# Two mixture-of-experts stages: combine weights spread over the partitions by DMA from HBM instead of by matmuls with 0/1 weights

## Chip, cores and metric

One Trainium2 chip, 8 cores, each of which runs the same program on its own 16 of the 128 batch rows; nothing passes between cores. The metric is the device time of the slowest core in microseconds, lower is better.

## What is computed

Two transformer blocks on x of shape (128, 64, 128), float32: cross attention and a mixture of experts, twice. A core has 16 x 64 = 1024 tokens, 8 tiles of 128, which the expert stages take in two sets of 512. The parts that matter here:

```python
# expert stage 0: 32 experts of width 64 and a shared one, top 4 of 8 groups, then top 8 experts
combine = jnp.zeros((T, E), flat.dtype).at[jnp.arange(T)[:, None], topk_i].add(topk_w)
def body(acc, expert):
    wg, wu, wd, w = expert
    h = jax.nn.silu(flat @ wg.T) * (flat @ wu.T)
    return (acc + w[:, None] * (h @ wd.T), None)
# expert stage 1: 8 experts of width 512, top 2
h1 = jax.nn.gelu(jnp.einsum('bth,efh->btef', x, w1) + b1, approximate=False)
expert_outputs = jnp.einsum('btef,ehf->bteh', h1, w2) + b2
mixed_output = jnp.sum(topk_expert_outputs * topk_weights[..., None], axis=2)
```

## The kernel before

It is one program of four stages, one after the other, with a barrier of all engines between them: `attention_0`, `experts_0`, `attention_1`, `experts_1`. Every engine has its instructions written out in order; semaphores connect them. Float32 products are made of three matmuls on the parts hi and lo of both factors (hi x hi, hi x lo, lo x hi).

In the expert stages the hidden units lie on the 128 partitions and the 512 tokens of a set along the free axis. A weight of a token for an expert has therefore to stand in all partitions that the expert's hidden units take (64 in stage 0, two experts a step; 128 in stage 1, four steps an expert). Before, the [128 tokens, experts] weights are split by VectorE into three bf16 parts (`split_weights`), turned by PE (`turn_weights`), copied by ScalarE (`keep_weights`) to `weightsT`, and one bf16 matmul with a matrix of zeros and ones (`pick0`, `pick1`) puts them into the PSUM tile `spread`, once a step in stage 0, once in four steps in stage 1 (L901 and L1550, `spread_weights`).

A step g of `experts_0` (34 of them, 17 for each set; the 17th, the shared expert, has 64 rows and no weight): PE makes gate (3 matmuls), spreads the weights of step g-1, makes up (3), and makes the down products of step g-4 (3, L891 to L893). ScalarE: gated = silu(gate), L972. VectorE: raised = up x gated (L1029, "R" below), then for step g-1 hidden = spread x raised (L1011, "H"). ScalarE rounds it to hidden_hi (L962), GpSimd subtracts: hidden_lo (L949, "L"). Between these VectorE, PE and ScalarE do, in pieces put at given steps, the layer norm, the router and the choice of experts for the second set, and in the second half what the next stage needs.

A step q of `experts_1` (64, 32 for each set): PE makes up (3 matmuls, L1568 to L1570) and the down products of six steps before (L1541 to L1543); ScalarE gelu (L1613); VectorE hidden = spread x active (L1646, "H"); ScalarE hidden_hi (L1602) and GpSimd hidden_lo (L1517, "L") for three steps of four. Of each fourth step VectorE makes both parts itself, with a cast (L1649) and a subtraction (L1651). Four steps are one expert. The bias b2 enters as three bf16 matmuls with `weightsT` (L1536). SyncE only stores the output (L1507).

gate, up and spread have two PSUM banks each in stage 0, four for up and two for spread in stage 1. The waits for them:

```python
if g > 1:
    pe.wait_ge(hidden_ready, g - 1 if j >= 2 else g - 2)
pe.matmul(spread[:, j % 2, :], s.pick0[:, j, :], f0.weightsT[:, n, :], start=True, stop=True).then_inc(spread_mm, 1)
```

## Time and profile before

| | |
|---|---|
| median of 3 runs | 453.25 us (450.73 to 454.85) |
| profiled execution | span 450.7 us on its slowest core (core 3), the run of 450.73 us |
| spans of the 8 cores | 435.3 to 450.7 us |
| busy on core 3 | PE 394.1, VectorE (DVE) 309.6, ScalarE (ACT) 232.2, GpSimd (POOL) 192.2 us |
| first matmul of `experts_0`, of `experts_1` | 96.35 us, 334.68 us after the start |

The profile is one execution on the slowest core. PE is TensorE, SP is SyncE. A line "L1646" is a line of the program. Busy time counts what an engine executes; an instruction that is held up by another engine while it runs is busy too, with a longer duration. The releaser of a wait is the last event before its end. The runs of the table and the profile agree: the span is the whole time.

### The profile page before, as it was taken

To read this page: it belongs to the slowest core of one execution; us is meant where nothing else is said; L and a number is where in the kernel's file an instruction comes from. 1 tells how busy PE (TensorE), PEld (TensorE's weight loads), DVE (VectorE), ACT (ScalarE), POOL (GpSimd) and SP (SyncE) were. 2 spreads that over 40 slices of the span, in tenths; PEclk is the share of its full clock that TensorE was granted. 3 is DMA by queue.
4 is the path that set the end of the run, shared out by engine and by line. 5 is a ranking of instruction groups with operands and counts; after the bars stand their busy time and mean duration, and the time that the engine had idled before them with its cause. 6 is when DMAs were issued, how large, how long until landed. Compare 5 with 4: busy or idle time off the path is not lost. (4 is left out here: it accounts for less than half of the span.)

```text
span 450.7 us, 6189 instructions; the slowest of 8 cores (435.3 to 450.7 us)
## 1 busy us (share of the span) xinstructions
PE 394.1 (87%) x2144; PEld 310.3 (69%) x2144; DVE 309.6 (69%) x599; ACT 232.2 (52%) x398; POOL 192.2 (43%) x149
## 2 busy tenths in 40 slices
PE   2556887759999999998999999899889897999996
PEld 1445666536766667787789889779776674767774
DVE  2519578978587585565647737765868998767874
ACT  2453886614745445525712812722446565667662
POOL 2025253704545543311715504601805564666673
PEclk9969899669999999995858957976999899899999
DMA  6950111000000000020110210110000000000000
GB/s 169 198 178 16 45 60 60 1 1 0 2 1 1 1 0 2 0 95 0 48 47 1 55 41 0 47 48 1 0 2 0 0 2 1 0 1 23 1 1 23
DMA packets 5145, 13.21 MB, mean 29 GB/s; under 512 B 1641, under 2 KB 2306, under 8 KB 4858
## 3 DMA queue, kind: packets, MB, share of 16 engines
q1 hardware_dynamic: 3530, 8.56, 7.1%
q0 software_dynamic: 1152, 4.19, 3.0%
q8 instruction: 17, 0.28, 0.3%
q10 hardware_dynamic: 432, 0.07, 0.1%
q14 instruction: 14, 0.11, 0.1%
HBM read 12.29 MB, written 0.52 MB: 28 GB/s over the span
## 5 line engine op out<-in xcount | busy, mean ns | idle before, releaser
L1517 POOL TENSOR_TENSOR e_hidden_lo<-e_hidden,e_hidden_hi 128x512 fp32r<-128x512 f32 x48 | 65.3, 1368 | 53.6 <-ACT e_hidden_hi L1602 52.7
L949 POOL TENSOR_TENSOR e_hidden_lo<-e_hidden,e_hidden_hi 128x512 fp32r<-128x512 f32 x32 | 41.9, 1309 | 56.3 <-ACT e_hidden_hi L962 56.0
L1613 ACT ACTIVATE e_active<-e_up,b_sb 128x512 f32<-128x512 f32 x64 | 43.5, 685 | 19.6 <-PE e_up L1570 19.5
L1646 DVE TENSOR_TENSOR e_hidden<-e_spread,e_active 128x512 f32<-128x512 f32 x64 | 42.5, 688 | 14.9 <-ACT e_active L1613 11.3
L1166 POOL TENSOR_TENSOR a_probs<-a_probs,a_rden 128x512 f32<-128x512 f32 x16 | 17.2, 1098 | 72.4 <-DVE a_rden L1223 72.4
L1377 PEld LDWEIGHTS a_scores<-ctxT_sb,fa_g 128*128 128x128 f32 x256 | 44.1, 268 | 4.9 <-issue 4.9
L1377 PE MATMUL a_scores<-ctxT_sb,fa_g 128*128 128x64 f32 x256 | 46.8, 359 | 0.0
L1029 DVE TENSOR_TENSOR e_raised<-e_up,e_gated 128x512 f32<-128x512 f32 (+1 forms) x34 | 23.4, 688 | 24.8 <-PE e_up L876 18.1
L1602 ACT ACTIVATE e_hidden_hi<-e_hidden 128x512 fp32r<-128x512 f32 x48 | 29.9, 625 | 15.9 <-DVE e_hidden L1646 15.9
L972 ACT ACTIVATE e_gated<-e_gate 128x512 f32<-128x512 f32 (+1 forms) x34 | 20.1, 593 | 25.1 <-PE e_gate L876 25.1
L962 ACT ACTIVATE e_hidden_hi<-e_hidden 128x512 fp32r<-128x512 f32 x34 | 21.3, 628 | 21.4 <-DVE e_hidden L1011 21.2
L1327 ACT ACTIVATE a_probs<-a_probs 128x1024 f32<-128x1024 f32 x8 | 8.5, 1057 | 41.4 <-DVE a_probs L1216 41.4
L1568 PE MATMUL e_up<-zT_hi,w_hi 128*128 128x512 f32 x64 | 27.8, 435 | 1.1 <-PEq L1106 1.1
L456 POOL TENSOR_TENSOR a_probs<-a_probs,a_rden 128x1024 f32<-128x1024 f32 x8 | 15.2, 1902 | 29.9 <-DVE a_rden L512 29.9
L1214 DVE TENSOR_REDUCE a_top<-a_scores 128x16 f32<-128x1024 f32 x8 | 9.8, 1225 | 25.3 <-PE a_scores L1377 25.3
L1570 PE MATMUL e_up<-zT_hi,w_lo 128*128 128x512 f32 x64 | 25.8, 403 | 0.0
L1569 PE MATMUL e_up<-zT_lo,w_hi 128*128 128x512 f32 x64 | 25.7, 401 | 0.0
L726 PE MATMUL a_scores<-a_kz,a_qm 128*128 128x256 f32 x64 | 19.1, 451 | 3.2 <-ACT a_qm L604 3.2
L1011 DVE TENSOR_TENSOR e_hidden<-e_spread,e_raised 128x512 f32<-128x512 f32 x32 | 21.7, 678 | 0.0
L1393 PE MATMUL late<-a_u_hi,mn_hi 128*128 128x256 f32 x64 | 20.3, 317 | 0.0
L1649 DVE CAST e_hidden_hi<-e_hidden 128x512 fp32r<-128x512 f32 x16 | 19.0, 1190 | 1.5
L874 PE MATMUL e_up<-zT_hi,w_hi 128*128 128x512 f32 (+1 forms) x34 | 19.8, 583 | 0.0
(294 smaller groups left out, 1120.0 us busy)
## 6 DMA issues: line engine op xcount, KB each, us to landing
a_staging<-in_w_moe POOLq DMA_DIRECT2D x8, 512.0 KB, 3.9
a_staging<-in_w_moe SPq DMA_DIRECT2D x5, 640.0 KB, 4.6
fa_g<-in_wq SPq DMA_DIRECT2D x1, 512.0 KB, 10.1
fa_g<-in_wk SPq DMA_DIRECT2D x1, 512.0 KB, 11.0
fa_g<-in_wv SPq DMA_DIRECT2D x1, 512.0 KB, 12.6
fa_g<-in_wo SPq DMA_DIRECT2D x1, 512.0 KB, 16.4
ctx_sb<-in_ctx SPq DMA_DIRECT2D x1, 512.0 KB, 11.9
out<-x_sb SPq DMA_DIRECT2D x2, 256.0 KB, 2.0
```

Of the source, the lines that this page charges most:

```text
L949: pool.tensor_tensor(hidden_lo[:, g % RING, :], hidden[:, g % RING, :], hidden_hi[:, g % RING, :].bitcast(F32), ALU.subtract).then_inc(hid ...
L962: act.activation(hidden_hi[:, g % RING, :], hidden[:, g % RING, :], ACT.Copy, bias=0.0).then_inc(hidden_hi_ready, 1)
L1011: dve.tensor_tensor(hidden[:, g % RING, :], spread[:, j % 2, :], raised[:, g % 2, :], ALU.mult).then_inc(hidden_ready, 1)
L1029: dve.tensor_tensor(raised[0:m, g % 2, :], up[0:m, g % 2, :], gated[0:m, g % 2, :], ALU.mult).then_inc(raised_ready, 1)
L1377: last = pe.matmul(scores[:, t, r, b, :], fa.g[:, r, 2 * t + b, :, :].rearrange("p h i -> p (h i)"), s.ctxT[:, at:at + S], start=False, st ...
L1517: pool.tensor_tensor(hidden_lo[:, q % RING, :], hidden[:, r, :], hidden_hi[:, q % RING, :].bitcast(F32), ALU.subtract).then_inc(lo_by_pool, 1)
L1568: pe.matmul(up[:, q % 4, :], w_hi, z_hi, start=True, stop=False)
L1569: pe.matmul(up[:, q % 4, :], w_hi, z_lo, start=False, stop=False)
L1570: pe.matmul(up[:, q % 4, :], w_lo, z_hi, start=False, stop=True).then_inc(up_mm, 1)
L1602: act.activation(hidden_hi[:, q % RING, :], hidden[:, q % 4, :], ACT.Copy, bias=0.0).then_inc(hi_ready, 1)
L1613: act.activation(active[:, q % 4, :], up[:, q % 4, :], ACT.Gelu, bias=s.b1[:, q:q + 1]).then_inc(active_ready, 1)
L1646: dve.tensor_tensor(hidden[:, r, :], spread[:, e % 2, :], active[:, r, :], ALU.mult).then_inc(hidden_ready, 1)
```

## The change

The combine weights are no longer split into bf16 parts nor multiplied by 0/1 matrices. VectorE writes them as float32 into one [128, 128] tile, expert by tile; one PE transpose turns it, ScalarE copies it to SBUF (`weightsT`), SyncE stores it to a scratch tensor `rows` in HBM, waits until it has landed, and then loads each expert's row of 512 tokens into all partitions that need it, with a partition step of zero. `spread` is in SBUF: in stage 0 a ring of four [128, 512] buffers, filled by two DMAs of 64 partitions a step; in stage 1 the space of the tensor `fa_g`, one [128, 512] buffer for each of the 8 experts. The PSUM banks of `spread` go to gate and up: three each (`AHEAD`) in stage 0, six for up (`UPS`) in stage 1. `raised` gets three buffers. The bias b2 is one float32 matmul with the rows loaded once more as [8, 512] (`combine`). Some pieces of the work for the second set are put a few steps earlier. The constants pick0, pick1 and identb are no longer loaded. The diff, cut (left out: declarations, the removal of the constants):

```diff
+    def token_weights(self):
+        return self.weights[:, 0:4 * self.experts].rearrange("p (e t) -> p t e", t=4)
     def turn_weights(self, pe, n, bank):
-        pe.wait_ge(self.parts_ready, n + 1)
-        for t in range(4):
-            last = pe.transpose(self.of_bank(bank)[:, t * P:(t + 1) * P],
-                                self.parts[:, t, :, :].rearrange("p c e -> p (c e)"), self.s.identb[:, :])
-        last.then_inc(self.weights_mm, 1)
+        pe.wait_ge(self.weights_made, n + 1)
+        pe.transpose(bank, self.weights[:, :], self.s.ident[:, :]).then_inc(self.weights_mm, 1)
     def keep_weights(self, act, n, bank):
         act.wait_ge(self.weights_mm, n + 1)
-        act.activation(self.weightsT[:, n, :], self.of_bank(bank), ACT.Copy, bias=0.0).then_inc(self.weights_ready, 1)
+        if n > 0:
+            act.wait_ge(self.weights_stored, 16 * n)
+        act.activation(self.weightsT[:, :], bank[0:4 * self.experts, :], ACT.Copy, bias=0.0).then_inc(self.weights_ready, 1)
+    def store_weights(self, sp, n):
+        sp.wait_ge(self.weights_ready, n + 1)
+        sp.dma_start(self.rows[n].rearrange("e (t p) -> (e t) p", t=4), self.weightsT[:, :]).then_inc(self.weights_stored, 16)
+    def spread_row(self, sp, n, e, dst, landed):
+        sp.dma_start(dst, self.rows[n, e].partition_broadcast(dst.shape[0])).then_inc(landed, 16)
...
             for g in range(STEPS):
                 n, j = g // C0, g % C0
                 m = rows(j)
-                if g > 1:
-                    pe.wait_ge(gated_ready, g - 1)
-                product(gate[0:m, g % 2, :], n, GATE0 + j * P, m).then_inc(gate_mm, 1)
+                if g == 0:
+                    f0.turn_weights(pe, 0, turned[:, 0:P])
+                if g >= AHEAD:
+                    pe.wait_ge(gated_ready, g - AHEAD + 1)
+                product(gate[0:m, g % AHEAD, :], n, GATE0 + j * P, m).then_inc(gate_mm, 1)
                 if n == 1 and 13 <= j < 17:
                     next_g(2 * (j - 13) + 1)
-                if g > 0 and (g - 1) % C0 < C0 - 1:
-                    spread_weights(g - 1)
-                if g > 1:
-                    pe.wait_ge(raised_ready, g - 1)
-                product(up[0:m, g % 2, :], n, UP0 + j * P, m).then_inc(up_mm, 1)
-                if g == 0:
-                    f0.turn_weights(pe, 0, turned)
+                if g >= AHEAD:
+                    pe.wait_ge(raised_ready, g - AHEAD + 1)
+                product(up[0:m, g % AHEAD, :], n, UP0 + j * P, m).then_inc(up_mm, 1)
...
-                if n == 0 and j == 16:
-                    f0.turn_weights(pe, 1, turned)
+                if n == 0 and j == 14:
+                    f0.turn_weights(pe, 1, turned[:, 0:P])
...
+        @block.sync
+        def _(sp):
+            for n in range(GROUPS):
+                f0.store_weights(sp, n)
+                sp.wait_ge(f0.weights_stored, 16 * (n + 1))
+                for j in range(C0 - 1):
+                    k = (C0 - 1) * n + j
+                    if k >= SPREADS:
+                        old = k - SPREADS
+                        sp.wait_ge(hidden_ready, old + old // (C0 - 1) + 1)
+                    for half in range(2):
+                        f0.spread_row(sp, n, 2 * j + half, spread[64 * half:64 * half + 64, k % SPREADS, :], landed[k % SPREADS])
...
-                    dve.wait_ge(spread_mm, (C0 - 1) * n + j + 1)
-                    dve.tensor_tensor(hidden[:, g % RING, :], spread[:, j % 2, :], raised[:, g % 2, :], ALU.mult).then_inc(hidden_ready, 1)
+                    k = (C0 - 1) * n + j
+                    dve.wait_ge(landed[k % SPREADS], 32 * (k // SPREADS + 1))
+                    dve.tensor_tensor(hidden[:, g % RING, :], spread[:, k % SPREADS, :], raised[:, g % AHEAD, :],
+                                      ALU.mult).then_inc(hidden_ready, 1)
...
         @block.sync
         def _(sp):
+            for n in range(N):
+                f1.store_weights(sp, n)
+                sp.wait_ge(f1.weights_stored, 16 * (n + 1))
+                if n > 0:
+                    sp.wait_ge(bias_mm, n)
+                sp.dma_start(combine[:, :], f1.rows[n]).then_inc(combine_landed, 16)
+                for e in range(E1):
+                    if n > 0:
+                        sp.wait_ge(hidden_ready, C * (n - 1) + 4 * e + 4)
+                    f1.spread_row(sp, n, e, spread[:, e, :], landed[e])
...
-                    for k in range(3):
-                        pe.matmul(out_sum[:, :], s.b2_parts[:, k, :], f1.weightsT[:, n, :], start=(k == 0), stop=False)
+                    pe.wait_ge(combine_landed, 16 * (n + 1))
+                    pe.matmul(out_sum[:, :], s.b2[:, :], combine[:, :], start=True, stop=False).then_inc(bias_mm, 1)
...
-                        if q == 27:
-                            f1.turn_weights(pe, 1, turned)
+                        if q == 22:
+                            f1.turn_weights(pe, 1, for_weights[1])
...
-                dve.wait_ge(spread_mm, 8 * n + e + 1)
+                dve.wait_ge(landed[e], 16 * (n + 1))
...
-                dve.tensor_tensor(hidden[:, r, :], spread[:, e % 2, :], active[:, r, :], ALU.mult).then_inc(hidden_ready, 1)
+                dve.tensor_tensor(hidden[:, r, :], spread[:, e, :], active[:, r, :], ALU.mult).then_inc(hidden_ready, 1)
```

PE in `experts_0`, one whole step before (gate, spread, up, down products of step g-4):

```order
L874 MATMUL e_gate<-zT_hi,w_hi 128x512
L875 MATMUL e_gate<-zT_lo,w_hi 128x512
L876 MATMUL e_gate<-zT_hi,w_lo 128x512
L901 MATMUL e_spread<-weightsT,pick 128x512
L874 MATMUL e_up<-zT_hi,w_hi 128x512
L875 MATMUL e_up<-zT_lo,w_hi 128x512
L876 MATMUL e_up<-zT_hi,w_lo 128x512
L891 MATMUL late<-e_hidden_hi,w_hi 128x512
L892 MATMUL late<-e_hidden_lo,w_hi 128x512
L893 MATMUL late<-e_hidden_hi,w_lo 128x512
```

The same step of the changed kernel:

```order
L872 MATMUL e_gate<-zT_hi,w_hi 128x512
L873 MATMUL e_gate<-zT_lo,w_hi 128x512
L874 MATMUL e_gate<-zT_hi,w_lo 128x512
L872 MATMUL e_up<-zT_hi,w_hi 128x512
L873 MATMUL e_up<-zT_lo,w_hi 128x512
L874 MATMUL e_up<-zT_hi,w_lo 128x512
L889 MATMUL late<-e_hidden_hi,w_hi 128x512
L890 MATMUL late<-e_hidden_lo,w_hi 128x512
L891 MATMUL late<-e_hidden_hi,w_lo 128x512
```

The matmul between gate and up is gone; the rest stands as it did.

VectorE in `experts_1`, the last two experts before:

```order
L1646 TENSOR_TENSOR e_hidden<-e_spread,e_active 128x512 x4
L1649 CAST e_hidden_hi<-e_hidden 128x512
L1651 TENSOR_TENSOR e_hidden_lo<-e_hidden,e_hidden_hi 128x512
L1646 TENSOR_TENSOR e_hidden<-e_spread,e_active 128x512 x4
L1649 CAST e_hidden_hi<-e_hidden 128x512
L1651 TENSOR_TENSOR e_hidden_lo<-e_hidden,e_hidden_hi 128x512
```

And of the changed kernel:

```order
L1646 TENSOR_TENSOR e_hidden<-fa_g,e_active 128x512 x4
L1649 CAST e_hidden_hi<-e_hidden 128x512
L1651 TENSOR_TENSOR e_hidden_lo<-e_hidden,e_hidden_hi 128x512
L1646 TENSOR_TENSOR e_hidden<-fa_g,e_active 128x512 x4
L1649 CAST e_hidden_hi<-e_hidden 128x512
L1651 TENSOR_TENSOR e_hidden_lo<-e_hidden,e_hidden_hi 128x512
```

Nothing moves here; the first input of the product is `fa_g`, which is in SBUF, where it was `e_spread`, which is in PSUM.

## Rows read from the trace of the kernel before

**Rows 1.** The page: busy time of the engines, and its row on POOL's L1517.

```profile
PE 394.1 (87%) x2144; PEld 310.3 (69%) x2144; DVE 309.6 (69%) x599; ACT 232.2 (52%) x398; POOL 192.2 (43%) x149
...
L1517 POOL TENSOR_TENSOR e_hidden_lo<-e_hidden,e_hidden_hi 128x512 fp32r<-128x512 f32 x48 | 65.3, 1368 | 53.6 <-ACT e_hidden_hi L1602 52.7
```

**Rows 2.** Busy us (instructions) in stretches of the expert stages, clock, DMA share, GB/s.

```profile
102.06:141.51 39.45, 37.97 (x171) 27.28 (x170) 32.01 (x75) 21.50 (x37) 19.08 (x15) 1.00 0.00 1
141.51:189.66 48.15, 46.17 (x221) 34.10 (x220) 29.24 (x63) 25.23 (x46) 22.78 (x18) 1.00 0.00 1
338.56:394.26 55.70, 51.09 (x204) 36.68 (x203) 47.99 (x80) 34.49 (x60) 31.15 (x24) 0.94 0.00 1
394.26:444.93 50.67, 50.21 (x209) 36.81 (x208) 39.22 (x49) 33.87 (x56) 34.11 (x25) 1.00 0.02 6
422.92:428.98 6.06, 6.06 (x26) 4.52 (x25) 4.71 (x6) 4.31 (x8) 4.17 (x4) 1.00 0.01 3
```

**Rows 3.** Timeline (start, us), PE, experts_0: first gate matmul of two neighbouring steps.

```profile
144.21 0.40 PE L874 MATMUL e_gate<-zT_hi,w_hi 128*128 128x512 f32 x1
...
146.54 0.40 PE L874 MATMUL e_gate<-zT_hi,w_hi 128*128 128x512 f32 x1
```

**Rows 4.** Timeline, DVE, experts_1, one expert of the first half.

```profile
354.15 2.66 DVE L1646 TENSOR_TENSOR e_hidden<-e_spread,e_active 128x512 f32<-128x512 f32 x4 [0.19 <-issue]
356.90 1.51 DVE L1649 CAST e_hidden_hi<-e_hidden 128x512 fp32r<-128x512 f32 x1
358.48 1.62 DVE L1651 TENSOR_TENSOR e_hidden_lo<-e_hidden,e_hidden_hi 128x512 fp32r<-128x512 f32 x1
```

**Rows 5.** One line each: durations in ns (min/median/max), first and last start.

```profile
L1651 DVE TENSOR_TENSOR e_hidden_lo<-e_hidden,e_hidden_hi x16: 692/692/1629, 344.1 to 443.3; 128x512 fp32r<-128x512 f32 x16
...
L1649 DVE CAST e_hidden_hi<-e_hidden x16: 426/1353/1511, 343.5 to 441.9; 128x512 fp32r<-128x512 f32 x16
...
L1646 DVE TENSOR_TENSOR e_hidden<-e_spread,e_active x64: 676/691/693, 338.6 to 441.1; 128x512 f32<-128x512 f32 x64
...
L1011 DVE TENSOR_TENSOR e_hidden<-e_spread,e_raised x32: 669/679/681, 102.7 to 188.3; 128x512 f32<-128x512 f32 x32
```

**Rows 6.** Timeline, POOL, in the stretch of rows 4.

```profile
355.58 1.28 POOL L1517 TENSOR_TENSOR e_hidden_lo<-e_hidden,e_hidden_hi 128x512 fp32r<-128x512 f32 x1 [2.68 <-ACT e_hidden_hi L1602]
...
356.82 2.74 POOL L1517 TENSOR_TENSOR e_hidden_lo<-e_hidden,e_hidden_hi 128x512 fp32r<-128x512 f32 x2
...
358.06 1.50 POOL L1517 TENSOR_TENSOR e_hidden_lo<-e_hidden,e_hidden_hi 128x512 fp32r<-128x512 f32 x1
```

**Rows 7.** Waits in the last stage: who waited for whom, us, times, longest.

```profile
PEld late L172 <- DVE f_parts L216: 3.3, 1, 3.3
```

**Rows 8.** Groups of DVE in the first half of experts_1: busy us, mean ns.

```profile
L1646 DVE TENSOR_TENSOR e_hidden<-e_spread,e_active 128x512 f32<-128x512 f32 x32 | 21.1, 687 | 4.6 <-ACT e_active L1613 2.5 <-issue 1.6 <-POOL e_hidden_lo L1517 0.2
L1651 DVE TENSOR_TENSOR e_hidden_lo<-e_hidden,e_hidden_hi 128x512 fp32r<-128x512 f32 x8 | 8.3, 1042 | 0.6
L1649 DVE CAST e_hidden_hi<-e_hidden 128x512 fp32r<-128x512 f32 x8 | 8.2, 1027 | 0.7
```

**Rows 9.** DMA issues: KB each, median us from issue to landing.

```profile
a_staging<-in_w_moe SPq DMA_DIRECT2D x5, 640.0 KB, 4.6
out<-x_sb SPq DMA_DIRECT2D x2, 256.0 KB, 2.0
```

**Rows 10.** Timeline, SP's queue: one issue.

```profile
2.12 0.43 SPq L435 DMA_DIRECT2D x_sb<-in_x  x1
```

**Rows 11.** Timeline, start of experts_1: first matmul, copy of the weights, first H.

```profile
334.68 0.47 PE L1568 MATMUL e_up<-zT_hi,w_hi 128*128 128x512 f32 x1 [1.14 <-PEq L1106]
...
336.23 0.57 ACT L178 ACTIVATE weightsT<-e_spread 24x512 bf16<-24x512 bf16 x1
...
338.56 1.89 DVE L1646 TENSOR_TENSOR e_hidden<-e_spread,e_active 128x512 f32<-128x512 f32 x3 [0.16 <-issue]
```

**Rows 12.** Timeline, DVE, experts_0: the first H.

```profile
102.67 0.68 DVE L1011 TENSOR_TENSOR e_hidden<-e_spread,e_raised 128x512 f32<-128x512 f32 x1
```

More of the change, by code:

```diff
@@ L297, in weigh_two @@
         dve.wait_ge(self.tanh_out, n + 1)
[L298 to L300 removed]
+        if n > 0:
+            dve.wait_ge(self.weights_mm, n)
+        dve.scalar_tensor_tensor(out=self.token_weights(), in0=self.shifted[:, :, :], scalar=1.0, in1=self.s.rank.sel[:, :, :],
+                                 op0=ALU.add, op1=ALU.mult).then_inc(self.weights_made, 1)
 class FrontA:
@@ L479, in _ @@
             pool.memset(s.scratch[:, :], 0.0)
+            pool.memset(s.f1.weights[:, :], 0.0)
             pool.memset(s.ones[:, :], 1.0).then_inc(zeroed, 1)
@@ L844, in sem @@
             return ctx.enter_context(nc.semaphore("e0_" + name))
-        gated, raised, hidden = sb("gated", [P, 2, 512]), sb("raised", [P, 2, 512]), sb("hidden", [P, RING, 512])
+        gated, raised, hidden = sb("gated", [P, 2, 512]), sb("raised", [P, AHEAD, 512]), sb("hidden", [P, RING, 512])
+        spread = sb("spread", [P, SPREADS, 512])
         hidden_hi, hidden_lo = sb("hidden_hi", [P, RING, 512], F32R), sb("hidden_lo", [P, RING, 512], F32R)
         yT = sb("yT", [P, 512])
-        gate, up, spread = ps("gate", [P, 2, 512]), ps("up", [P, 2, 512]), ps("spread", [P, 2, 512])
+        gate, up = ps("gate", [P, AHEAD, 512]), ps("up", [P, AHEAD, 512])
         out_sum, turned = s.late, ps("turned", [P, 512])
         attended = s.late[:, 2 * P:4 * P]
-        gate_mm, up_mm, spread_mm, down_mm = sem("gate_mm"), sem("up_mm"), sem("spread_mm"), sem("down_mm")
+        gate_mm, up_mm, down_mm = sem("gate_mm"), sem("up_mm"), sem("down_mm")
+        landed = [sem(f"spread_landed_{k}") for k in range(SPREADS)]
         gated_ready, raised_ready, hidden_ready = sem("gated_ready"), sem("raised_ready"), sem("hidden_ready")
@@ L893, in down_product @@
                 pe.matmul(out_sum[:, :], w_lo, hi, start=False, stop=(j == C0 - 1)).then_inc(down_mm, 1)
-            def spread_weights(g):
-                n, j = g // C0, g % C0
-                if j == 0:
-                    pe.wait_ge(f0.weights_ready, n + 1)
-                if g > 1:
-                    pe.wait_ge(hidden_ready, g - 1 if j >= 2 else g - 2)
-                pe.matmul(spread[:, j % 2, :], s.pick0[:, j, :], f0.weightsT[:, n, :], start=True, stop=True).then_inc(spread_mm, 1)
             def next_g(c):
@@ L971, in _ @@
                     act.wait_ge(raised_ready, g - 1)
-                act.activation(gated[0:m, g % 2, :], gate[0:m, g % 2, :], ACT.Silu, bias=0.0).then_inc(gated_ready, 1)
-                if g == 0:
-                    f0.keep_weights(act, 0, turned[:, :])
+                act.activation(gated[0:m, g % 2, :], gate[0:m, g % AHEAD, :], ACT.Silu, bias=0.0).then_inc(gated_ready, 1)
                 if n == 1 and 13 <= j < 17:
@@ L1543, in down_product @@
                 pe.matmul(out_sum[:, :], w_lo, hi, start=False, stop=(q == C - 1)).then_inc(down_mm, 1)
-            def spread_weights(n, q):
-                if q == 0:
-                    pe.wait_ge(f1.weights_ready, n + 1)
-                if C * n + q > 4:
-                    pe.wait_ge(hidden_ready, C * n + q - 4)
-                pe.matmul(spread[:, q // 4 % 2, :], s.pick1[:, q // 4, :], f1.weightsT[:, n, :], start=True,
-                          stop=True).then_inc(spread_mm, 1)
             def turn_attended():
@@ L1612, in _ @@
                         act.wait_ge(hidden_ready, g - 3)
-                    act.activation(active[:, q % 4, :], up[:, q % 4, :], ACT.Gelu, bias=s.b1[:, q:q + 1]).then_inc(active_ready, 1)
+                    act.activation(active[:, q % 4, :], up[:, g % UPS, :], ACT.Gelu, bias=s.b1[:, q:q + 1]).then_inc(active_ready, 1)
                     if g >= 2:
@@ L1751, in laid_out @@
     shared_down[0:I0] = v["L0_ffn_shared_down_w"].T
-    one = np.uint16(0x3F80)
-    pick = np.zeros((3, E0, 16, 2, I0), np.uint16)
-    for e in range(E0):
-        pick[:, e, e // 2, e % 2, :] = one
     place = np.zeros((4, 2, 2, 8, 2, 2, D), np.float32)
```

131 lines of the change are left out of this document (52 added, 79 removed).

## Prediction

> **What bounds the kernel now.** The summary of the page comes first [rows 1]: PE is busy for 87% of 450.7 us, DVE for 69%, POOL for 43%. An average can't price this change, so the next view is the busy time of the two expert stages: in the first one PE is busy for 37.97 of 39.45 us with the first set of tokens and for 46.17 of 48.15 us with the second, in the last stage for 51.09 of 55.70 and 50.21 of 50.67 us [rows 2]. The rate of matmuls is read from two gate products of neighbouring steps: 144.21 to 146.54 is 2.33 us for ten matmuls, 0.233 us each [rows 3]. In the second half of the last stage, four steps (one expert, "a group" below) take 6.06 us, with 25 matmuls, which is 5.8 us of PE [rows 2]. So PE paces both stages where nothing else happens. In the first half of the last stage it doesn't: 32 steps take 55.70 us against 50.67 us for the second 32, and DVE is busy for 47.99 of them [rows 2]. The DVE rows of one group there show why [rows 4]: four hidden products in 2.66 us, then a cast of 1.51 us and a subtraction of 1.62 us, whose shortest runs are 0.426 and 0.692 us [rows 5].
>
> **Who blocks whom.** This is what the prediction rests on. The subtraction (L1651) reads hidden and hidden_hi, both in SBUF; it takes 692 ns or up to 1629 ns. The product of the same size beside it (L1646) reads one input from PSUM (spread), one from SBUF, and lies between 676 and 693 ns in all 64 cases; so does L1011 in the first expert stage (669 to 681, 32 cases) [rows 5]. The POOL rows give the other side [rows 4, 6]: three subtractions of POOL start at 355.58, 356.82 and 358.06, the first lasting 1.28. At that length the second ends at 358.10, and DVE's cast, started at 356.90, ends at 358.41; the third ends at 359.56 and DVE's L1651, started at 358.48, ends at 360.10, 0.54 us later. POOL's third took 1.50 us and ended 1.155 us after the cast. So a DVE operation with two SBUF inputs and a POOL operation run one after the other, whole; one with an input in PSUM is never held. The Trainium skill says the same ("SBUF — State Buffer", Who interferes with whom): a DVE instruction with two SBUF inputs contends with a GpSimd instruction that reads SBUF, and the second to issue waits for the whole of the first. The trace agrees, 692 against 1629 ns.
>
> **What the change takes off PE.** In the first expert stage 32 spreading products go: 32 x 0.233 = 7.4 us, all of it on the path only if PE still sets the pace. In the second, 16 go (3.7 us); three bf16 bias products become one in fp32, taken as no change. The split of weights on DVE goes, four operations for each of four sets: about 1 us each time, and with it the stall of PE of 3.3 us at the turn of the second set of weights [rows 7]. Neither is credited by itself: the last stage is priced below from DVE's and POOL's own work, in which that stall lies. Deeper PSUM buffers (3 gate and 3 up banks for 2, 6 up banks for 4) let PE run ahead; that gains only what PE now waits, and in the first expert stage it is idle for 1.48 and 1.98 us of the two sets [rows 2].
>
> **What it adds: time on DVE and POOL.** The weights now come from SBUF, so all 32 products L1011 and all 64 L1646 join the class of L1651. Their own length stays: 691 ns with an input in PSUM, 692 with both in SBUF [rows 5]. The Trainium skill ("VectorE: DVE Perf Modes", The TRN2 errata) has 120 fixed cycles for a PSUM source and 58 for SBUF, an estimate of 0.065 us saved on each, 4 us on 64; the rows show no such difference, and they decide.
>
> Second expert stage, one group, in DVE's order H0 H1 H2 H3, cast, subtraction, and POOL's L0 L1 L2, each after its H through ACT. H0 to H2 run at 0.61 spacing, 1.91 us; L0, asked for at about 1.45, follows with 1.155; H3 0.54; L1 1.155; cast 0.31; L2 1.155; subtraction 0.54; drain and semaphore 0.20. The sum is 6.96 us. With POOL held until all four H are through, the same pieces give about 6.7. PE wants 24 x 0.233 = 5.6 for it, so PE is no longer what ends last: the pair DVE plus POOL is. Every handover price is from [rows 4, 6].
> - Second half: 8 groups x 6.96 = 55.7, plus 0.6 for the update between them, 56.3 against 50.7 [rows 2]: +5.6 us.
> - First half: DVE also does the layer norm and the router of the second set. Its busy time beyond H, cast and subtraction is 47.99 - 21.1 - 8.3 - 8.2 = 10.4 us [rows 2, 8]. Part of that is waiting for POOL already, and part can lie beside POOL's work, so between 4 and 8 come on top: 55.7 + 4 to 8 is 60 to 64, taken 62.2, against 55.7: +6.5 us.
> - Bounds for the group: from 6.06 (no new waiting) to the plain sum 3 x 1.29 + 4 x 0.69 + 0.43 + 0.69 + 0.4 = 8.15. I take 6.96 as the handovers were seen.
>
> First expert stage, by step: H and L after each other need 0.54 + 1.155 = 1.70 us, R (one input in PSUM) overlaps POOL. PE needs 9 x 0.233 = 2.10. So in the second set, with 29.24 us of DVE in 48.15 [rows 2], PE keeps the pace and keeps 16 x 0.233 = 3.7 us. In the first set DVE is already busy for 32.01 of 39.45 us [rows 2] and holds the scoring of the second set; 17 steps at PE's new pace would take 35.7. DVE's 32 plus 16 blocked products at about 0.5 us and its semaphore gaps come to 41: +1.5 us instead of a gain. Together -2.2 us, between -7.4 and +6.
>
> **What it adds: the way through HBM.** The weights of set 0 go PSUM, ACT, DMA out, DMA in, in front of the first H. A DMA of 256 KB from SBUF to HBM took 2.0 us to land, issuing one costs SP 0.43 [rows 9, 10]. In the last stage ACT's copy ends at 336.8 now [rows 11]; with 128 columns it ends about 336.6, the store lands at 338.6, the combine and the first spread are issued by 339.5 and land at about 341.3. H0 started at 338.56 [rows 11]. ACT's ring of four and the PE's six banks don't help it, since all behind H0 is bound by DVE: +2.8 us. In the first stage PE turns the weights first of all, at 96.4, so two DMAs land near 102, and H0 stands at 102.67 [rows 12]: 0. The later sets have two steps or more: 0. In the loop 256 KB a step in 2.1 us is 125 GB/s; 640 KB took 4.6 us, 142 GB/s [rows 9], and the ring of four buffers hides the latency. Less loading at the start (pick0 is 384 KB) gains nothing: it is queued behind what PE waits for.
>
> **Sum.** -2.2 + 2.8 + 6.5 + 5.6 = +12.7 us. The profiled execution is the run of 450.73 us, the lowest of three, and its span is all of it; that gives 463.4. The median is 2.5 us above it, so the forecast is 466 us. A measurement here tells about 1% from no change.
>
> **Rivals.**
> - The products of DVE slip in between POOL's (POOL idles for 53.6 us in front of L1517 in all [rows 1]), and the gain on PE survives: this ends faster. It decides at a group of less than 5.8 us; then -7.4 in the first stage, -3.7 and -3.3 in the last, -1 for DVE's split, +2.8 for the DMA: 440. For it: POOL is busy for 4.17 of 6.06 us only [rows 2]. Against it: DVE's two-input work by the handovers (4 x 0.54 + 0.31 + 0.54 = 3.0 us) and POOL's 3.5 don't fit into 5.8. Chance 0.08.
> - Loss and gain about cancel: groups near 6.3, and the first stage keeps its 7.4: 453 to 457. Chance 0.14.
> - The waits are dearer than the handovers: each operation costs its full length, 8.15 a group, and DVE becomes the bound in the first stage too: 16 x (8.15 - 6.96) = 19 more, 485. Chance 0.13.
> - The DMAs don't keep up: two spreads of 64 partitions take more than 2.1 us of the queue, and every step of the first stage waits. At 2.6 us a step it gives 34 x 0.5 = 17 on top of 466, 483. No row shows such a small broadcast in a running loop. Chance 0.05.
> - The forecast, 458 to 474: 0.60.
>
> **How the numbers follow.** The predicted time is the likeliest case's. The range must leave out no more than 0.2: leaving out the first rival and the far ends of the third and fourth gives 454 to 482. Faster by over 1% is the first rival and a sliver, 0.09; within 1% (448.7 to 457.8) 0.13; slower 0.78.
>
> **What the profile of the changed kernel would show.** H in both expert stages with a median of over 1 us or a maximum near 1.8 where it was 0.69, and POOL's L up to 1.6 more often; groups of the second half near 7 us; PE idle for 15 to 20% of the last stage, waiting for POOL's L; the second set of the first stage at 2.1 us a step; H0 of the last stage about 6.7 us behind the first matmul instead of 3.9 [rows 11]. If H stays at 0.69 throughout, the forecast is wrong at its root; if groups are at 6.1 with H at 1.2, the blocking is hidden by work I counted in series; if H0 comes ten us behind the first matmul, the DMA chain was mis-sized.

## The result and the profile after

The changed kernel takes 478.07 us (median of four runs, 471.49 to 479.04) against 453.53 us (four runs, 450.73 to 454.85): slower. The ratio is 1.045, 95% interval 1.032 to 1.058; that of the two medians would be 1.054. The profiled execution is the run of 478.13 us, with a span of 476.3 us on core 5; that of before had 450.7 us on core 3. Of its page, two rows that answer to [rows 1]:

```profile
PE 399.8 (84%) x2082; PEld 321.9 (68%) x2082; DVE 338.2 (71%) x583; ACT 230.7 (48%) x398; POOL 201.6 (42%) x145
...
L1529 POOL TENSOR_TENSOR e_hidden_lo<-e_hidden,e_hidden_hi 128x512 fp32r<-128x512 f32 x48 | 73.5, 1548 | 62.4 <-ACT e_hidden_hi L1602 62.1
```

PE has 62 matmuls less and is busy for 5.7 us more; VectorE, with fewer instructions, for 28.6 more. Where the 25.6 us lie is read first, from three stretches of each: first expert stage (first gate product to last subtraction), attention, last stage. Busy us and number of instructions of PE, PEld, DVE, ACT and POOL, granted clock, DMA share, GB/s; after, core 5:

```profile
96.60:195.90 99.30, 88.33 (x373) 67.63 (x373) 77.51 (x150) 49.18 (x86) 44.66 (x32) 0.92 0.28 87
195.90:344.00 148.10, 141.65 (x800) 125.77 (x798) 89.43 (x162) 58.22 (x101) 49.45 (x40) 0.77 0.09 29
344.00:470.40 126.40, 107.93 (x403) 80.53 (x404) 108.09 (x134) 69.40 (x119) 73.54 (x48) 0.89 0.11 36
```

The same of before, core 3, and the first expert stage by its two sets of tokens:

```profile
96.40:191.00 94.60, 90.91 (x411) 66.09 (x411) 66.27 (x158) 49.27 (x86) 41.86 (x32) 0.98 0.00 1
191.00:334.70 143.70, 136.10 (x800) 120.58 (x798) 91.21 (x165) 58.25 (x101) 49.59 (x40) 0.81 0.10 30
334.70:445.00 110.30, 105.22 (x428) 75.96 (x429) 88.97 (x138) 70.95 (x119) 65.27 (x48) 0.97 0.01 3
102.67:144.40 41.73, 39.74 (x177) 28.60 (x177) 33.05 (x79) 23.52 (x40) 21.85 (x17) 1.00 0.00 1
144.40:191.00 46.60, 44.89 (x215) 33.01 (x214) 28.93 (x64) 23.97 (x43) 20.01 (x16) 1.00 0.00 1
```

PE has fewer matmuls in both expert stages, and both are longer: +4.7 and +16.1 us. Attention, with the same 800 matmuls, is 4.4 us longer at a lower granted clock. The other cores show which of this is the change: their expert stages agree (94.0 to 95.3 before, 98.4 to 100.6 after; 108.7 to 111.5 before, 126.1 to 129.7 after), while attention took 128.8 to 143.7 before and 126.0 to 148.0 after, by the clock that each core was granted. The middle of the eight spans moves from 439.9 to 460.6 us, +20.7, and that is the two expert stages (+20.8 on the slowest cores) alone. The clock in attention differs from run to run and decides which core is slowest: ratios and intervals in this document are of undisturbed executions only, medians and ranges are of all, and where too few were undisturbed for an interval, stage lengths of all cores are compared in its place.

The sets of the first expert stage, then start, first and second half of the last one, after, core 5 (compare [rows 2]):

```profile
102.70:148.50 45.80, 39.18 (x158) 29.64 (x157) 37.53 (x74) 23.37 (x40) 21.87 (x16) 0.93 0.33 100
148.50:195.90 47.40, 43.04 (x200) 33.12 (x199) 36.74 (x64) 24.34 (x43) 22.79 (x16) 0.96 0.23 73
344.00:350.90 6.90, 6.45 (x26) 4.36 (x26) 1.85 (x10) 2.62 (x5) 0.00 (x0) 1.00 0.28 87
350.90:413.90 63.00, 51.11 (x192) 40.07 (x193) 55.92 (x75) 35.08 (x60) 36.27 (x24) 0.86 0.18 59
413.90:469.00 55.10, 48.97 (x184) 35.26 (x183) 48.95 (x49) 31.70 (x54) 36.46 (x24) 0.92 0.02 5
```

The durations of VectorE's operations (ns, min/median/max) answer to [rows 5]. The products with the weights are no longer all alike: the shortest are as before, the longest 1790.

```profile
L1646 DVE TENSOR_TENSOR e_hidden<-fa_g,e_active x64: 677/691/1790, 350.9 to 465.6; 128x512 f32<-128x512 f32 x64
L1012 DVE TENSOR_TENSOR e_hidden<-e_spread,e_raised x32: 673/1067/1789, 102.7 to 192.5; 128x512 f32<-128x512 f32 x32
L1649 DVE CAST e_hidden_hi<-e_hidden x16: 426/1339/1362, 357.1 to 467.7; 128x512 fp32r<-128x512 f32 x16
L1651 DVE TENSOR_TENSOR e_hidden_lo<-e_hidden,e_hidden_hi x16: 691/1602/1629, 357.6 to 468.8; 128x512 fp32r<-128x512 f32 x16
```

One group of four steps in the second half of the last stage, VectorE, then the POOL rows of the same stretch:

```profile
442.96 3.59 DVE L1646 TENSOR_TENSOR e_hidden<-fa_g,e_active 128x512 f32<-128x512 f32 x4 [0.19 <-issue]
446.64 1.35 DVE L1649 CAST e_hidden_hi<-e_hidden 128x512 fp32r<-128x512 f32 x1
448.06 1.63 DVE L1651 TENSOR_TENSOR e_hidden_lo<-e_hidden,e_hidden_hi 128x512 fp32r<-128x512 f32 x1
449.88 3.59 DVE L1646 TENSOR_TENSOR e_hidden<-fa_g,e_active 128x512 f32<-128x512 f32 x4 [0.19 <-issue]
...
444.39 4.74 POOL L1529 TENSOR_TENSOR e_hidden_lo<-e_hidden,e_hidden_hi 128x512 fp32r<-128x512 f32 x3 [2.68 <-ACT e_hidden_hi L1602]
```

442.96 to 449.88 is 6.92 us a group (6.06 before, [rows 2]). The first three products start before POOL's first subtraction (444.39), which is itself held until the third has ended and so lasts 1.60 us. The fourth product, the cast and the subtraction then alternate, whole, with POOL's three: four products in 3.59 us that took 2.66 [rows 4]. That is why the median of L1646 stays at 691.

The start of the last stage (compare [rows 11]): first matmul, store of the weights, spread of the experts' rows, first hidden product, with its wait for the DMA.

```profile
343.96 0.47 PE L1570 MATMUL e_up<-zT_hi,w_hi 128*128 128x512 f32 x1 [0.93 <-PEq L1106]
...
345.79 0.33 SPq L185 DMA_DIRECT2D f_rows<-f_weightsT  x1
...
347.55 3.94 SPq L189 DMA_DIRECT2D fa_g<-f_rows  x8
...
350.91 1.90 DVE L1646 TENSOR_TENSOR e_hidden<-fa_g,e_active 128x512 f32<-128x512 f32 x3 [3.30 <-DMA fa_g<-f_rows]
```

This is the only wait of VectorE for one of the new DMAs; the 64 spreads of the first stage (128 KB, 2.9 us each) are never waited for.

Last, something that the two sets of the first expert stage did not have before: their granted clock was 1.00 on every core, now it is 0.93 to 0.96 (0.93 and 0.96 on core 5). PE in the second set, after:

```profile
169.08 0.39 PE L874 MATMUL e_up<-zT_hi,w_lo 128*128 128x512 f32 x1
171.03 0.50 PE L889 MATMUL late<-e_hidden_hi,w_hi 128*128 128x512 f32 x1 [1.56 <-POOL e_hidden_lo L950]
...
173.85 0.66 PE L328 MATMUL e_turned<-ident_sb,fa_z 128*128 128x128 f32 x2 [1.84 <-DVE fa_z L114]
174.16 0.78 PE L872 MATMUL e_gate<-zT_hi,w_hi 128*128 128x512 f32 x1
174.73 0.63 PE L873 MATMUL e_gate<-zT_lo,w_hi 128*128 128x512 f32 x1
175.16 0.63 PE L874 MATMUL e_gate<-zT_hi,w_lo 128*128 128x512 f32 x1
```

Behind two waits of 1.56 and 1.84 us the matmuls stand 0.43 us apart, not 0.23: 1.2 GHz for 2.4.

### The profile page after: what moved, and what is told of

Same layout as the page of the kernel before. It is cut to its first block and busy times, and to the rows that moved or that the text cites. A ratio compares the mean times of both kernels' runs of the same rounds, so it can differ in the third digit from the quotient of the medians.

```text
span 476.3 us, 6111 instructions; the slowest of 8 cores (454.7 to 476.3 us)
## 1 busy us (share of the span) xinstructions
PE 399.8 (84%) x2082; PEld 321.9 (68%) x2082; DVE 338.2 (71%) x583; ACT 230.7 (48%) x398; POOL 201.6 (42%) x145
## 5 line engine op out<-in xcount | busy, mean ns | idle before, releaser
L1529 POOL TENSOR_TENSOR e_hidden_lo<-e_hidden,e_hidden_hi 128x512 fp32r<-128x512 f32 x48 | 73.5, 1548 | 62.4 <-ACT e_hidden_hi L1602 62.1
L950 POOL TENSOR_TENSOR e_hidden_lo<-e_hidden,e_hidden_hi 128x512 fp32r<-128x512 f32 x32 | 44.7, 1398 | 58.5 <-ACT e_hidden_hi L963 58.3
L1646 DVE TENSOR_TENSOR e_hidden<-fa_g,e_active 128x512 f32<-128x512 f32 x64 | 54.7, 886 | 12.3 <-ACT e_active L1613 5.2
L1376 PEld LDWEIGHTS a_scores<-ctxT_sb,fa_g 128*128 128x128 f32 x256 | 49.0, 294 | 5.5 <-issue 5.5
L1376 PE MATMUL a_scores<-ctxT_sb,fa_g 128*128 128x64 f32 x256 | 51.8, 387 | 0.0
L1012 DVE TENSOR_TENSOR e_hidden<-e_spread,e_raised 128x512 f32<-128x512 f32 x32 | 35.7, 1115 | 0.0
L1326 ACT ACTIVATE a_probs<-a_probs 128x1024 f32<-128x1024 f32 x8 | 8.5, 1057 | 44.4 <-DVE a_probs L1216 44.4
L1571 PE MATMUL e_up<-zT_lo,w_hi 128*128 128x512 f32 x64 | 26.9, 420 | 0.0
L1572 PE MATMUL e_up<-zT_hi,w_lo 128*128 128x512 f32 x64 | 26.8, 419 | 0.0
L1651 DVE TENSOR_TENSOR e_hidden_lo<-e_hidden,e_hidden_hi 128x512 fp32r<-128x512 f32 x16 | 20.3, 1269 | 1.2
L721 PE MATMUL a_scores<-a_kz,a_qm 128*128 128x256 f32 x64 | 17.3, 417 | 3.2 <-ACT a_qm L599 3.2
## 6 DMA issues: line engine op xcount, KB each, us to landing
fa_g<-in_wk SPq DMA_DIRECT2D x1, 512.0 KB, 10.8
```

The costliest lines, as they stand in the source:

```text
L950: pool.tensor_tensor(hidden_lo[:, g % RING, :], hidden[:, g % RING, :], hidden_hi[:, g % RING, :].bitcast(F32), ALU.subtract).then_inc(hid ...
L1012: dve.tensor_tensor(hidden[:, g % RING, :], spread[:, k % SPREADS, :], raised[:, g % AHEAD, :], ALU.mult).then_inc(hidden_ready, 1)
L1376: last = pe.matmul(scores[:, t, r, b, :], fa.g[:, r, 2 * t + b, :, :].rearrange("p h i -> p (h i)"), s.ctxT[:, at:at + S], start=False, st ...
L1529: pool.tensor_tensor(hidden_lo[:, q % RING, :], hidden[:, r, :], hidden_hi[:, q % RING, :].bitcast(F32), ALU.subtract).then_inc(lo_by_pool, 1)
L1571: pe.matmul(up[:, g % UPS, :], w_hi, z_lo, start=False, stop=False)
L1572: pe.matmul(up[:, g % UPS, :], w_lo, z_hi, start=False, stop=True).then_inc(up_mm, 1)
```

## The experiments

**Does each stage pay by itself?** e0_only takes the diff's new `experts_0` and keeps the old `experts_1`; e1_only the reverse.

```diff
-super().__init__(nc, s, ctx, "f1", E1)
+super().__init__(nc, s, ctx, "f1", E1, True)   # e0_only: Front1 with bf16 parts, old experts_1
```

> The first expert stage is that of the changed kernel, the last stage with its weights on PE is that of the kernel before. If the blocking of two-input products by GpSimd, with what PE loses in clock while it waits, is the cost of the first stage, this stage stays at 99 to 100 us from its first gate product to its last subtraction (94.6 before), the last stage falls back to 110 to 112, and the time is 457 to 460 us. The terms of the prediction would give 453.5 - 2.2 = 451. A rival, that the two stages disturb each other through the longer program or the HBM traffic and not each by itself, gives a last stage of over 113 us here.

> The other half: the first expert stage with its weights on PE as before, the last stage by DMA. Blocking theory: last stage 126 to 128 us from first matmul to last subtraction (110.3 before), H0 7 us behind the first matmul, groups of four steps at 6.9 us, time 469 to 473 us. With the terms of the prediction (2.8 + 6.5 + 5.6) 468. If the two halves add up, this excess and that of the other run sum to the 24.5 us of the whole change.

e0_only took 461.7 us (five executions, 461.2 to 463.2) and e1_only 473.4 (four, 468.3 to 478.6) against 456.2 (seven, 449.6 to 459.8): +5.5 and +17.3, together 22.8 of the 24.5 us. These are medians without an interval; the first is 1.7 us above what was expected, the second 0.4. First stage 98.0 to 100.5 us in e0_only with a last stage of 108.9 to 111.8; last stage 126.7 to 131.4 in e1_only with a first stage of 94.1 to 95.2. Each stage is as long with the other one's old form as with its new one, so they don't disturb each other.

**Is it GpSimd?** pool_fill leaves all operands and DMAs and takes POOL's reading away, and with it the low parts; POOL's operation also gets shorter, 0.53 us.

```diff
-pool.tensor_tensor(hidden_lo[...], hidden[...], hidden_hi[...].bitcast(F32), ALU.subtract)
+pool.memset(hidden_lo[...].bitcast(F32), 0.0)
```

> The changed kernel with GpSimd's subtraction replaced by a fill of the same tile with zeros, which reads nothing: the low parts that GpSimd makes are left out of the output. Blocking theory: the products with both inputs in SBUF go back to 0.69 us although both inputs and all DMAs are as in the changed kernel. If the rival is true (the DMA writes or the SBUF source as such make them long), they keep their mean of 0.89 and 1.12 us.

Durations in pool_fill, both inputs in SBUF:

```profile
L1644 DVE TENSOR_TENSOR e_hidden<-fa_g,e_active x64: 681/692/694, 325.0 to 414.2; 128x512 f32<-128x512 f32 x64
L1011 DVE TENSOR_TENSOR e_hidden<-e_spread,e_raised x32: 673/681/691, 103.8 to 185.8; 128x512 f32<-128x512 f32 x32
```

All 96 are short again, and the time of two executions is 435.3 us (424.7 and 446.0). Neither the SBUF source nor the DMA writes make them long; POOL's reads do. The rule of the Trainium skill ("SBUF — State Buffer", Who interferes with whom) says it to the letter, contention "with a GpSimd instruction that reads SBUF, not with one that only writes it", and this trace agrees. The second set takes 43.0 us at a clock of 1.00, where it took 46.6 before, and a group 5.55 us (24 x 0.23) for 6.06: this is what there is to gain when POOL blocks nothing at all.

**With POOL still subtracting, but one operand in PSUM.** in_place writes gelu and the raised product back into the bank of `up`.

```diff
-act.activation(active[:, q % 4, :], up[:, g % UPS, :], ACT.Gelu, ...)
+act.activation(up[:, g % UPS, :], up[:, g % UPS, :], ACT.Gelu, ...)
-dve.tensor_tensor(raised[0:m, g % AHEAD, :], up[0:m, g % AHEAD, :], gated[0:m, g % 2, :], ALU.mult)
+dve.tensor_tensor(up[0:m, g % AHEAD, :], up[0:m, g % AHEAD, :], gated[0:m, g % 2, :], ALU.mult)
-    pe.wait_ge(active_ready, g - UPS + 1)      # and raised_ready in experts_0
+    pe.wait_ge(hidden_ready, g - UPS + 1)
```

> All DMAs, their waits and the order of the steps stay as in the changed kernel. Only the other operand of each hidden product moves to PSUM: the gelu (last stage) and the raised product (first stage) are written back into the bank of up that they are made from, so that the product with the weights again has one PSUM input. Blocking theory: all 96 products at 0.69 us, no dip of the granted clock in the expert stages, groups at 5.8 to 6.1, first stage 88 to 93 us, last stage 110 to 114 with its start still at 7 us; time 445 to 455 us. Rival, the DMA path (late landings, DMA writes into SBUF disturbing DVE): products stay long and the time stays at 470 to 480. Rival, the moved router steps and the order: nothing changes either.

```profile
L1642 DVE TENSOR_TENSOR e_hidden<-fa_g,e_up x64: 675/686/690, 332.1 to 434.2; 128x512 f32<-128x512 f32 x64
L1012 DVE TENSOR_TENSOR e_hidden<-e_spread,e_up x32: 669/677/690, 102.5 to 187.2; 128x512 f32<-128x512 f32 x32
```

All 96 at 0.69 again with the DMAs in place. 451.5 us against 456.2; first stage 91.5 to 93.6 us, last 112.2 to 115.9, of which the start is 6.8 to 10.0. Three misses: groups at 6.15, just over the range; the last stage on some cores over its 114 us; and the clock still dips, once in the first stage on six of the eight cores, and in the first half of the last stage on all eight (0.88 to 0.91, where before had 0.94 on seven and 1.00 on one).

**Without any blocking in the last stage.** low_on_dve gives all low parts there to VectorE and all high parts to ScalarE, more work for VectorE; before_low_on_dve does the same to the kernel before.

```diff
-@block.gpsimd ... pool.tensor_tensor(hidden_lo[...], hidden[...], hidden_hi[...], ALU.subtract)
+def low(g):                  # VectorE, three steps behind; hidden in a ring of 6
+    dve.wait_ge(hi_ready, g + 1)
+    dve.tensor_tensor(hidden_lo[...], hidden[...], hidden_hi[...], ALU.subtract)
```

> The changed kernel, with the last stage's low parts all made by VectorE and its high parts all by ScalarE: GpSimd has nothing left to do there, the operands of the hidden products stay both in SBUF, the DMAs stay. VectorE gets 48 more subtractions and loses 16 casts. By counting work alone this should make VectorE the bound and the stage slower (4 + 4 operations of 0.69 us a group where there were 4 + 2). Blocking theory: it gets faster: products and subtractions all at 0.69, groups at 5.5 to 5.6 us (PE's 24 matmuls) for 6.91, second half 45 to 47 us for 55.8, first half 50 to 54 for 63 to 64.7, start as before at 7 us, first expert stage unchanged at 99; time 455 to 460 us for 478. If it is the SBUF source or the DMA traffic that costs, groups stay at 7 or go above.

> The same edit on the kernel before, with weights spread by PE in both stages. It tells how much of the last stage's time before was blocking of the cast and the subtraction by GpSimd, which the change then added to. Blocking theory: 25 matmuls a group set the pace, 5.8 us for 6.06, second half 47 us for 50.7, first half about 52 for 55.7 to 57; 445 to 450 us against 454 to 456. If the router's work and not the blocking makes the first half long, it stays at 55 or more.

The two halves of low_on_dve's last stage, core 3:

```profile
349.90:396.60 46.70, 41.25 (x173) 32.48 (x174) 43.88 (x88) 36.88 (x65) 0.00 (x0) 0.93 0.24 73
396.60:444.80 48.20, 47.79 (x205) 37.66 (x205) 43.45 (x68) 39.40 (x67) 0.00 (x0) 1.00 0.03 11
```

VectorE executes 88 operations in the first half where it had 60, and is busy for 43.88 us in place of 55.92; the half takes 46.7 us where it took 63.0. Groups without other work take 5.55 us. The second half, at 48.2, is over the 45 to 47 expected. 452.8 us against 453.75, ratio 0.999 (0.989 to 1.009): this edit alone makes up for the whole change. On the kernel before it gives 448.6 us, ratio 0.988 (0.980 to 0.996): first half 48.5 us for 55.6 to 57.0, better than expected, second half 51.5 where 47 was expected and before had 49.2 to 50.7. So the blocking also lay in the kernel before, in its first half; its second half gained nothing by being rid of POOL, as PE is busy for all 6.06 us of a group there [rows 2], and a group still takes 6.07.

**The start.** early_start turns and copies the weights ahead of everything else and issues the first spread ahead of the combine rows.

```diff
+f1.turn_weights(pe, 0, for_weights[0])     # ahead of the loop, and keep_weights on ScalarE too
 f1.spread_row(sp, n, e, spread[:, e, :], landed[e])
+if e == 0: sp.dma_start(combine[:, :], f1.rows[n])
```

> The changed kernel with the way of the first weights of the last stage cut short: PE turns them ahead of its first up product, ScalarE copies them ahead of the first gelu, and SP issues the first expert's spread ahead of the combine rows. The copy ends 1.0 us sooner and the spread is issued 0.33 us sooner, so H0 should stand 5.6 to 5.9 us behind the first up product instead of 7.0, and nothing else moves: 1.3 us in all. If the landing of the broadcast itself is what jitters (7 to 10 us seen on different cores), the spread over the cores stays as wide as it is.

One execution, 471.9 us. H0 stands 5.1 to 5.3 us behind the first up product on six cores and 6.9 and 7.2 on two; after stands at 6.8 to 9.1. A little more than expected, and the jitter of the landing stays.

**All together.** best is in_place, low_on_dve and early_start in one; best_again the same code; best_gate_bank keeps the raised product in gate's bank.

```diff
-dve.tensor_tensor(up[0:m, g % AHEAD, :], up[0:m, g % AHEAD, :], gated[...], ALU.mult)     # best
+dve.tensor_tensor(gate[0:m, g % AHEAD, :], up[0:m, g % 2, :], gated[...], ALU.mult)       # best_gate_bank, AHEAD = 4
```

> In place operands in PSUM in both stages, low parts on VectorE in the last one, and the early start, together: first stage 93.4 us as with the operands in place, start of the last stage 5.8, its first half 50 to 53, its second 45 to 46.5, no dip of the clock in the second half. Against 451.5 with the operands in place: 6 less in the first half of the stage, 3 in the second, 1.3 to 2 in the start; 440 to 443 us, which beats both kernels. If PE's wait for the hidden product (its bank is held longer) sets the pace instead, groups stay at 6.15 and the time is 447.

> The same code as the run named best, beside the other one on the same chip: 436 to 444 us, first expert stage 91.5 to 93.5 us, last stage 100 to 102.

> As the run named best, but in the first expert stage the raised product is written into the bank that the gate product came from (free once ScalarE has read it) and not into up's: a ring of four gate banks, which are held until the hidden product, and two up banks, freed by the raised product as in the kernel before. With up's banks held the second set took 44.8 us where GpSimd's fill gave 43.0. If what is missing there is PE's wait for a bank, the second set goes to 43.0 to 43.5 and the first to 41 or less, 2 to 3 us off in all. If it isn't the bank, both stay.

best took 440.8 us (five executions, 431.8 to 467.1) against 453.75 (seven, 448.4 to 463.3): ratio 0.966, interval 0.956 to 0.975, which rests on few executions. The stage lengths don't depend on them: 91.5 to 93.5 us for the first expert stage on the eight cores and 100.0 to 103.0 for the last, against 94.0 to 95.3 and 108.7 to 111.5 before. Its sets and halves on its slowest core:

```profile
100.00:141.00 41.00, 36.09 (x157) 26.91 (x156) 31.36 (x73) 22.65 (x40) 20.95 (x17) 1.00 0.36 107
141.00:186.00 45.00, 42.31 (x201) 32.00 (x199) 29.38 (x64) 24.07 (x43) 20.62 (x16) 1.00 0.28 83
333.20:380.60 47.40, 45.59 (x179) 34.69 (x180) 43.97 (x89) 36.91 (x65) 0.00 (x0) 0.89 0.23 78
380.60:428.80 48.20, 47.80 (x206) 37.65 (x205) 43.37 (x68) 39.39 (x66) 0.00 (x0) 1.00 0.04 11
```

best_again gave 442.5 (438.4 to 447.7) against 454.1. best_gate_bank gave 449.5 (433.8 to 452.1), with the second set at 44.8 us as in best: a bank isn't what in_place's second set lacks against pool_fill's 43.0. The traces show what it is. Two operations of VectorE's layer norm for the next stage are held by a subtraction of POOL, in in_place (core 2):

```profile
155.27 1.29 POOL L950 TENSOR_TENSOR e_hidden_lo<-e_hidden,e_hidden_hi 128x512 fp32r<-128x512 f32 x1 [1.04 <-ACT e_hidden_hi L963]
155.41 1.18 DVE L75 SCALAR_TENSOR_TENSOR ln_var<-ln_rstd,ln_var 128x4 f32<-128x4 f32 x1
161.85 1.57 DVE L114 TENSOR_SCALAR fa_z<-x_sb,ln_mean,ln_rstd 128x128 f32<-128x128 f32 x2
```

and not in pool_fill (core 1):

```profile
156.86 0.16 DVE L75 SCALAR_TENSOR_TENSOR ln_var<-ln_rstd,ln_var 128x4 f32<-128x4 f32 x1
162.35 0.76 DVE L114 TENSOR_SCALAR fa_z<-x_sb,ln_mean,ln_rstd 128x128 f32<-128x128 f32 x2
```

1.02 and 0.81 us are 1.8, all of the difference between 44.8 and 43.0; no experiment moves these two alone. The kernel before has both holds too: L75 takes 1.18 to 1.19 us there on every core.

**Is it standstill that lowers the clock?** stall_once and stall_longer put one wait for two or three unused DMAs into the kernel before.

```diff
+if g == C0 + 3:
+    pe.wait_ge(held, 16 * 2)               # 16 * 3 in stall_longer
 product(gate[0:m, g % 2, :], n, GATE0 + j * P, m).then_inc(gate_mm, 1)
```

> The kernel before with one wait put into TensorE's second set of the first expert stage, ahead of the gate product of its fourth step, for two DMAs one after the other that move 64 KB each and that nothing uses: about 3.4 us of standstill. Everything else is as before. If standstill alone makes the granted clock fall, this stretch, at 1.00 on every core before, shows less than 1.00, matmuls behind the stall are spaced 0.43 us instead of 0.23 for some us, and the set takes 46.6 + 3.4 + 1.3 to 1.6 us. If the dips in the changed kernel came from something else (DMA, the mix of work), the set takes 46.6 + 3.4 at most and the clock stays at 1.00.

> The kernel before with one wait of TensorE in the second set of the first expert stage, as in the run named stall_once, but for three DMAs in a row, which land 1.5 us each: a standstill of 3.1 us where that run had 1.6 and kept its clock on the core that the chip had not slowed. If standstill makes the granted clock fall, some or all cores show under 1.00 in this set (1.00 on all before), the matmuls behind the stall spaced by 0.43 us for 3 to 4 us, and those cores take 1.3 to 1.6 us longer for the set than cores at 1.00, which take 46.6 + 3.1 = 49.7. If it is not the standstill, all cores stay at 1.00 and near 49.7.

stall_once is inconclusive: 477.9 us, but with a granted clock of 0.81 on all cores in the later stages, on six of them already ahead of the wait. Its standstill also was 1.4 to 1.7 us and not the 3.4 expected. Cores 6 and 7 were still at 1.00 there; they stood still for 1.60 and 1.65 us, and the clock stayed at 1.00 behind it. In stall_longer, 465.0 us (two executions), all eight cores stood still for 3.1 to 3.2 us. Six cores, 7 among them, kept 1.00 and took 49.9 to 50.0 us for the set; core 0 fell to 0.97 and took 51.3, core 6 to 0.91 and took 54.1. Behind the same wait, core 6:

```profile
150.03 0.77 PE L876 MATMUL e_gate<-zT_hi,w_hi 128*128 128x512 f32 x1 [3.12 <-DMA there<-ident_sb]
150.60 0.63 PE L877 MATMUL e_gate<-zT_lo,w_hi 128*128 128x512 f32 x1
151.02 0.63 PE L878 MATMUL e_gate<-zT_hi,w_lo 128*128 128x512 f32 x1
```

and core 7:

```profile
149.55 0.47 PE L876 MATMUL e_gate<-zT_hi,w_hi 128*128 128x512 f32 x1 [3.21 <-DMA there<-ident_sb]
149.85 0.39 PE L877 MATMUL e_gate<-zT_lo,w_hi 128*128 128x512 f32 x1
150.07 0.40 PE L878 MATMUL e_gate<-zT_hi,w_lo 128*128 128x512 f32 x1
```

So a standstill of 3.1 us can bring the clock down, and then costs 1.3 us (core 0) or 4.1 us (core 6) on top of itself. Why two cores of eight, these runs don't show, and no run has the changed kernel's own pair of waits (1.56 and 1.84 us) without its blocking. What ties the dip of the second set to the blocked products is that it comes and goes with them: it is there on every core in after, e0_only, low_on_dve and early_start, and on none in in_place, best and pool_fill. For the first set that doesn't hold: pool_fill, with no product blocked, has a clock of 0.92 to 0.96 there on every core. What brings those dips stays open.

## Why the prediction was right in sign and small in size

Forecast 466 us, range 454 to 482, measured 478.07: inside, but above the 458 to 474 that had a chance of 0.60, and the move was 24.5 us where 12.7 was forecast. By its steps:

- **Who blocks whom**: right, and shown by pool_fill (same operands, POOL doesn't read, 0.69) and in_place (POOL reads, one operand in PSUM, 0.69).
- **The group of the last stage**: forecast 6.96 us, measured 6.92; second half forecast 56.3, measured 55.8 on seven cores and 56.4 on core 5. The handovers read from one group of before carried over.
- **First half**: forecast 62.2, measured 63.0 on core 5, up to 64.7 on others. Forecast +6.5, measured +7.3.
- **Start**: forecast H0 6.7 us behind the first matmul, measured 7.0, up to 9.1 on another core. Two errors in it cancel: the store landed in 1.4 us (345.79 to 347.22) and not 2.0, and the first spread needed 3.4 (347.55 to 350.91) and not 1.8. The bias product and the DMAs of the later sets cost nothing, as forecast.
- **The first expert stage: this step failed.** Forecast -2.2 us, measured +4.7. By sets on core 5: the first +4.1 us where +1.5 was forecast, the second +0.8 where -3.7 was. The prediction let PE keep the pace of 2.10 us a step through the whole second set, because a blocked product and POOL's subtraction need only 1.70. Steps without other work do run at 2.09 us, but the set takes 47.4 us, not 46.6 - 3.7 = 42.9. Three things were wrong in it:
  - The credit. The spreading matmuls were counted in full, 16 x 0.233, also where PE doesn't set the pace. Each of the last two whole steps of the set takes 3.76 or 3.77 us before and 3.75 after. While VectorE makes the norm of the next stage, two hidden products are 4.74 us apart before, 4.74 after and 4.71 in in_place. So in_place, with no product blocked and the clock at 1.00, takes 44.8: 1.8 of the 3.7. The rest appears only in pool_fill (43.0), where POOL no longer holds L75 and L114.
  - The wait. In that stretch L75 starts at 165.10 behind a subtraction of POOL and takes 1.18 us. The next hidden product comes late (168.29), POOL's result with it, and PE, further ahead than before, waits 1.56 us. The following product (170.30) is blocked for 0.54 us and L114 is held, and PE waits 1.84 us more. In before it waited 0.62 and 0.66 us. A sum of two engines' durations tells whether they keep up, not how late each result is.
  - The clock, which was taken as fixed. Core 5 has two dips in the first set and one in the second (0.93 and 0.96). One costs 1.3 us on stall_longer's core 0, and 1.3 in after itself: its first set takes 44.4 and 44.5 us on the two cores at 0.96, and 45.7 to 45.8 on the six at 0.93. In in_place the first set takes 41.0 us on core 2 at 1.00 and 42.6 on core 0 at 0.96.

  Worked out from these, and not measured by itself: the first set without its two dips is 45.8 - 2.6 = 43.2, 1.5 more than before, which is the forecast for it. The second without its one is 46.1; the blocked products are the 1.3 from there to in_place, the held norm the 1.8 from there to pool_fill.
- **Attention**: taken as unchanged. It is 4.4 us longer on the core that happens to be slowest, and 126 to 133 us on the rest against 129 to 138 before. Its clock goes with it (0.77 against 0.81). A core with so long an attention stage is no mark of the change: before_low_on_dve, with before's first expert stage and attention, has one of 148.8 us, also at 0.77. Whether the change makes such a core more frequent, no experiment here tells.

The sum for the profiled executions: +0.2 ahead of the first gate product, +4.7, +4.4, +16.1 and +0.2 at the end make 25.6. The forecast of the last stage, 14.9, was 1.2 short, that of the first 6.9, and attention makes the other 4.4. Of the rivals none came: groups far below 8.15, the DMAs kept up. Of the signs named for the profile, L1012's median over 1 us, L1646's maximum near 1.8, groups near 7 us and H0 at 6.7 came; PE was idle for 14.6% of the last stage (126.40 and 107.93 us), just under the 15 to 20; the second set at 2.1 us a step did not come.

## What to carry to other kernels

Before an operand moves from PSUM to SBUF, look at who else is on that engine pair: the work taken off TensorE was real (1.8 us in a set, 0.5 us in a group, once no product was blocked), and it was lost because VectorE products now took turns with GpSimd. Keep one operand in PSUM, by writing back in place if need be, or give the pair's second engine nothing that reads SBUF; an engine with more operations and no one to wait for was faster here than two that block each other. Look for small operations too: one on four columns took 1.18 us in place of 0.16 beside a GpSimd subtraction, in the kernel before as well. Credit a removed matmul only in the steps that TensorE paces. Price a stall on TensorE with the clock that may fall behind it, and price a chain by the lateness of its results, not by the sum of busy times.
